# A recommender kernel with three attention layers: long VectorE and ScalarE operations one to a bank, and SyncE's program written by banks

## The chip, the cores and the metric

The kernel runs on all 8 cores of one Trainium2 chip; every core takes 256 of the 2048 samples and exchanges nothing with the others. The metric is the device time of the slowest core in microseconds (us). Engines are called by the names of the profile: PE (TensorE), DVE (VectorE), ACT (ScalarE), POOL (GpSimd) and SP (SyncE, which here only issues DMAs).

## What is computed

Per sample, 39 fields (13 dense values times an embedding, 26 rows gathered from tables) give 39 vectors of 64 numbers. Three attention layers with 8 heads run over the 39 fields, and two dense networks (2496 to 1024 to 512 to 256) run over the first and the last field vectors:

```
q, v   = x @ wq.T, x @ wv.T                 # per sample 39 x 64, 8 heads of 8
scores = q q^T / sqrt(8)                    # 39 x 39 per head: queries are also the keys
x      = relu(softmax(scores) v + x @ wr.T) # three layers
out    = sigmoid(x0 @ lin_w.T + dnn(x0) + att_dnn(x3))
```

## The kernel before, in words

**Tiles and units.** A core's samples are packed in 11 chunks (`CHUNKS`, ten of 24 samples and a smaller last one). A *unit* `u` is one chunk in one layer, 33 in all, and `start(u)` is the number of *parts* ahead of it: a unit has 16 parts, that of the last chunk 12. Three parts (`HALF`) fill one *bank* of PSUM, so there are 172 banks, and a unit is 5.33 banks long. In `attention_stage` every engine has its own hand-written loop over the bank number `b`; the functions `..._at(u)` say in which bank an engine takes up a step of unit `u`. PE goes by two banks at a time.

**One bank.** PE forms the scores (L535, six matmuls into `psS`), DVE takes the maximum (`m`, L642), DVE or POOL writes minus the maximum on a diagonal (`m_diag`, L332; every second bank on POOL at first, all of them from bank 42), PE adds it (L544, "the shift"), ACT takes the exponential (`e_sb`, L697), and PE mixes the values with it (L571, into `psO`). In PE's pair of banks `b`, `b+1` stand scores(b), shift(b-2), scores(b+1), shift(b-1), the mixing that is due, and after it the unit's own products. `psS` has four banks (`RING`): scores(b) waits for the exponential of b-4, and shift(b) for the maximum and the diagonal of b.

**The long steps of a unit.** For unit `u+2`: PE turns the gathered rows (L278, first layer only), ACT takes them into `x` (`act_take`, L299), ACT rounds them (`act_high`, two halves, L312), DVE writes the rest (`dve_low`, two halves, L318), PE projects to `q` and the residual (`pe_project`, L287, four matmuls into both banks of `psP`), ACT copies them out (`act_copy_qr`, L345) and issues two DMAs to a DRAM tensor `q_rows` (`write_q`, L247). SP reads them back as `q_bd` and `q_heads` in seven DMAs (`read_q`, L256 and L260) once `q_out` says that they are written and `s_done` says that the unit two before has left the buffer, which is when bank ceil(start(j-1)/3)-1 has its scores. For unit `u+1`, PE forms the values (`pe_values`, L293) and ACT spreads them (`spread`, three, L353). After a unit is mixed DVE transposes it out of PSUM (`dve_turn_mixed`, L359), takes reciprocals (L362), POOL normalizes (`pool_norm`, L365), DVE transposes back (`dve_turn_back`, L371), SP moves the result across partitions with six DMAs (`move_o`, L271; it waits for that transpose and for the add of the unit before), DVE adds the residual (`dve_add`, L375, waits for those DMAs in `o_in`), and ACT takes the relu into `x` (`act_relu`, L380). In the first layer SP also copies every chunk's `x` for the dense network (`pair_chunk`, four DMAs, L115 and L117).

**What sets the order.** `starting(u)` is true for the nine units whose successors are still gathered. SP's program has no banks: for each `u` it issues `move_o(u-2)`, `read_q(u+2)`, `pair_chunk(u+2)`; a wait in it holds all that follows. `units`, `LAG` and `add_at` place the add of unit k at bank ceil(start(k+3)/3)+1. In `dense_stage` the last heads' steps (banks 173 and on, `late_steps`) are put between the pieces of the dense network: `vector_heads` and `scalar_heads` are called there, too.

Of the kernel before, what the change touches and what calls it, by code (L numbers as in the profile page):

```python
# [30 lines left out]
PACK = 3  # L31
LANES = 4
PAIR = 4 * 16
# [86 lines left out]
def attention_stage(nc, keep, sem, a, filled, ident, lin_w, w_ring, w0_in, x_pair, x_paired):  # L120
# [34 lines left out]
    with ExitStack() as ctx:  # L155
# [83 lines left out]

        def pair_chunk(sp, c):  # L240
            for half in range(2):
                copy_pair(sp, x_pair[half], x[c].rearrange("p g s f -> p (g s f)"), half, PACK * filled[c] // 2,
                          PACK * G4 * c, F, x_paired[c % 2])

# [156 lines left out]
        assert banks * HALF == parts  # L401
        steps = -(-start(slots) // (2 * HALF)) * 2
        first = lambda u: layer(u) == 0

        def added(u):

            return u - LAG if 0 <= u - LAG < units else None
# [15 lines left out]
        def at(b, when):  # L423
            return next((u for u in range(first_slot, slots) if when(u) == b), None)


        edges = [start(u) for u in range(units + 1)]
        mixed_before = {b: 0 for b in range(first_step, 1, 2)}
        for b in range(0, steps, 2):
            done = mixed_before[b]  # L430
            target = min(max(HALF * (b - 2), 0), parts)
            mixed_before[b + 2] = min([e for e in edges if done < e] + [target, target]) if done < target else done

        cut = mixed_at(units - 1) + 1
        heads_cut = cut - 3
        late_steps = range(heads_cut, steps)

        def vector_heads(dve, b, part):

            u = at(b - 1, mixed_at)  # L440
            if part == 0 and u is not None and 0 <= u < units:
# [4 lines left out]
            u = at(b - 3, mixed_at)  # L446
            if part == 0 and u is not None and 0 <= u < units:
# [4 lines left out]
            u = at(b, add_at)  # L452
            k = None if u is None else added(u)
            if part == 1 and k is not None:
                dve.wait_ge(o_in, O_IN * (k + 1))
                if k:
                    dve.wait_ge(x_relued, k)
                dve_add(dve, k)

        def pool_heads(pool, b):  # L460
            u = at(b - 1, mixed_at)
            if u is not None and 0 <= u < units:
                pool.wait_ge(recip_done, u + 1)
                if u:
                    pool.wait_ge(turned_back, u)
                pool_norm(pool)

        def scalar_heads(act, b):
            u = at(b - 6, mixed_at)
            if u is not None and units - 2 <= u < units:  # L470
                move_o(act, u)
            u = at(b - 1, add_at)
            k = None if u is None else added(u)
            if k is not None:
                act.wait_ge(res_added, k + 1)
                if first(k):

                    act.wait_ge(x_paired[k % 2], PAIR * (k // 2 + 1))
                act_relu(act, x[k % X_RING], x_relued)
# [5 lines left out]
        with nc.Block() as block:  # L485
            @block.sync
            def _(sp):
# [38 lines left out]
            @block.tensor  # L526
            def _(pe):
# [21 lines left out]
                for b in range(first_step, cut, 2):  # L549
# [25 lines left out]
                    if due:  # L575
                        last.then_inc(mix_done, len(due))
                    u = at(b, values_at)
                    if u is not None and 0 <= u + 1 < units:

                        pe.wait_ge(qr_copied, 2 * min(u + (2 if starting(u) else 3), units))  # L580
                        pe_values(pe, u + 1, layer(u + 1))
                    u = at(b, project_at)
# [12 lines left out]
                    if u is not None and u + 2 < CHUNKS:  # L595
                        c = u + 2
                        if c:

                            pe.wait_ge(qr_copied, 2 * c)
                        pe.wait_ge(gathered[c % XT_RING], GATHER * (c // XT_RING + 1))  # L600
                        pe_turn(pe, c)

            @block.vector
            def _(dve):
# [32 lines left out]
                for b in range(cut):  # L637
# [13 lines left out]
                    if u is not None and 0 <= u < units:  # L651
# [3 lines left out]
                        dve_turn_mixed(dve)  # L655
                    u = at(b - 1, split_at)
                    if u is not None and u + 2 < units:
# [25 lines left out]
            def _(act):  # L683
# [7 lines left out]
                for b in range(first_step, cut):  # L691
                    k = b - 2
                    if 0 <= k < banks:
                        act.wait_ge(shifted, k + 1)
                        if k >= E_RING:
# [3 lines left out]
                          .then_inc(exp_done, 1)  # L699
                    u = at(b - 1, values_at)  # L700
                    if u is not None and 0 <= u + 1 < units:
# [11 lines left out]
                    u = at(b, split_at)  # L713
                    if u is not None and u + 2 < units:
# [8 lines left out]
                        act_high(act, u + 2)  # L723
                    u = at(b - 1, project_at)
                    if u is not None and u + 2 < units:
# [11 lines left out]
def dense_stage(nc, sem, a, out, K0, lin_w, w_ring, w0_in, wide, x_pair, x_paired, x_all, qr_all,  # L737
# [26 lines left out]
    with ExitStack() as ctx:  # L764
# [67 lines left out]
        def high_rows(act, n, part):  # L832
            t = n * TURNS + part
            q = part % Q
            if n == 0 and part == 0:
                for k in range(2):
                    act.wait_ge(x_paired[k], PAIR * len(range(k, CHUNKS, 2)))
            if n == 1 and part < Q:
# [309 lines left out]
```

## Time and profile before

| | |
|---|---|
| median of three runs | 605.56 us (605.38 to 606.49) |
| the profiled execution, its time | 605.18 us |
| its span (slowest core, 7) | 602.9 us |
| spans of cores 0 to 3 | 586.3, 581.4, 589.5, 580.8 us |
| spans of cores 4 to 7 | 595.7, 600.9, 600.8, 602.9 us |
| busy share of the span | PE 82%, weight loads 72%, DVE 65%, ACT 59%, POOL 44% |
| attention stage on core 7 | first maximum at 44.86 us, last (bank 171) at 411.13 us |

The profile shows one execution on its slowest core. "Busy" is the time in which an instruction ran; the share of an engine is a mean over stages with different limits, so the stages are to be looked at one by one. A row of the timeline is: start in us, length in us, engine, line, operation, written tile `<-` read tiles, shape, how many in a row, and in brackets how long the engine sat idle before it and what released it. SPq and ACTq rows are DMA issues on those queues.

### The profile page before, as it was taken

The page shows a single profiled execution, that of the slowest core. Times are in us where ns is not written, and L with a number is a line of the kernel's source. Part 1 is how long each engine was busy: PE and PEld are TensorE (multiplying, and loading weights), DVE is VectorE, ACT ScalarE, POOL GpSimd, SP SyncE. Part 2 cuts the span into 40 slices and gives each one's busy share as a digit, 9 for nine tenths or more (in the row PEclk, how much of TensorE's full clock was granted, in tenths as well). Part 3 has the DMA queues.
Part 4 walks back from the last instruction along what each step waited for, and adds up shares of the span by engine and source line. Part 5 has one row for each costly group of instructions (what it writes and reads, how often), then busy time and mean ns, then how long its engine had stood idle before and what let it go on. Part 6 is the DMA issues. An engine that isn't in the chain of part 4 may idle for free. (4 is left out here: it accounts for less than half of the span.)

```text
span 602.9 us, 16930 instructions; the slowest of 8 cores (580.8 to 602.9 us)
## 1 busy us (share of the span) xinstructions
PE 493.1 (82%) x6955; PEld 434.7 (72%) x6955; DVE 393.4 (65%) x536; ACT 355.9 (59%) x594; POOL 264.0 (44%) x254
## 2 busy tenths in 40 slices
PE   0228877768797999989999999994688998999996
PEld 0227766657576878777877888883687997799995
DVE  4415587587575887858797777765968968444430
ACT  2225546565565687867887878764943449344443
POOL 5835776676554666666666666664000000000000
PEclk9998999998987999999999999997699999899999
DMA  6415546556443445574444453530089688394000
GB/s 121 77 41 116 119 97 142 117 111 142 100 112 90 107 106 123 165 188 114 100 110 109 111 113 99 115 84 19 0 275 321 196 175 284 108 330 173 1 1 0
DMA packets 89839, 74.02 MB, mean 123 GB/s; under 512 B 63175, under 2 KB 80200, under 8 KB 87522
## 3 DMA queue, kind: packets, MB, share of 16 engines
q1 hardware_dynamic: 79682, 62.79, 40.5%
q10 hardware_dynamic: 7968, 8.39, 4.9%
q0 software_dynamic: 2112, 1.77, 1.9%
q8 instruction: 54, 0.88, 0.6%
q14 instruction: 23, 0.19, 0.1%
HBM read 47.91 MB, written 8.07 MB: 93 GB/s over the span
## 5 line engine op out<-in xcount | busy, mean ns | idle before, releaser
L332 POOL TENSOR_TENSOR m_diag<-m,minus_diag 117x468 fp32r<-117x468 f32 x151 | 161.4, 1078 | 129.4 <-DVE m L642 129.2
L535 PE MATMUL psS<-q_heads,q_bd 128*117 128x156 f32 x1032 | 177.3, 308 | 13.7 <-ACT e_sb L697 7.6
L535 PEld LDWEIGHTS psS<-q_heads,q_bd 128*117 128x117 f32 x1032 | 156.0, 186 | 23.6 <-ACT e_sb L697 10.8
L642 DVE TENSOR_REDUCE m<-psS 117x12 f32<-117x468 f32 x172 | 106.3, 624 | 64.2 <-PE psS L535 53.7
L960 PE MATMUL ps<-xT,w_part 128*128 128x256 f32 x960 | 125.5, 291 | 17.6 <-DVE w_part L887 15.4
L960 PEld LDWEIGHTS ps<-xT,w_part 128*128 128x128 f32 x960 | 120.0, 196 | 23.3 <-DVE w_part L887 16.3
L697 ACT ACTIVATE e_sb<-psS 117x468 f32<-117x468 f32 x172 | 91.5, 563 | 51.5 <-PE psS L544 28.4
L544 PE MATMUL psS<-m_diag,ones_block 117*117 117x468 f32 x172 | 83.7, 486 | 13.3 <-POOL m_diag L332 12.7
L236 POOL DMA_INDIRECT xt<-in_table,rows x66 | 69.9, 1060 | 20.0 <-issue 15.7
L353 ACT ACTIVATE v_sb<-psP,is_sample 117x512 f32<-117x512 f32 x99 | 60.8, 685 | 28.1 <-PE psP L293 19.4
L883 ACT ACTIVATE w_part<-w_ring 128x1280 fp32r<-128x1280 f32 x32 | 40.6, 1270 | 61.3 <-PE ps L960 54.1
L887 DVE TENSOR_TENSOR w_part<-w_ring,w_part 128x1280 fp32r<-128x1280 f32 x32 | 47.7, 1490 | 44.2 <-ACT w_part L883 44.0
L571 PEld LDWEIGHTS psO<-e_sb,v_sb 117*32 117x32 f32 x4128 | 48.5, 110 | 34.1 <-issue 31.6
L571 PE MATMUL psO<-e_sb,v_sb 117*32 117x39 f32 x4128 | 61.2, 203 | 10.6 <-issue 10.4
L318 DVE TENSOR_TENSOR x_part<-x,x_part 64x468 fp32r<-64x468 f32 x66 | 45.1, 684 | 34.5 <-ACT x_part L312 32.5
L287 PE MATMUL psP<-x_part,wqr_part 128*128 128x468 f32 x132 | 39.7, 426 | 28.9 <-DVE x_part L318 25.1
L345 ACT ACTIVATE qr<-psP 128x468 f32<-128x468 f32 x66 | 33.7, 563 | 32.7 <-PE psP L287 29.0
L375 DVE TENSOR_TENSOR o_dense<-o_dense,qr 64x936 f32<-64x936 f32 x33 | 49.7, 1506 | 2.4 <-DMA o_dense<-o_back 1.4
L287 PEld LDWEIGHTS psP<-x_part,wqr_part 128*128 128x128 f32 x132 | 24.2, 204 | 33.8 <-DVE x_part L318 26.1
L380 ACT ACTIVATE x<-o_dense 64x468 f32<-64x468 f32 x66 | 39.6, 600 | 14.7 <-DVE o_dense L375 14.2
L365 POOL TENSOR_TENSOR o_normed<-o_turned,recips 128x480 f32<-128x480 f32 x33 | 36.1, 1095 | 26.1 <-DVE recips L362 25.9
L544 PEld LDWEIGHTS psS<-m_diag,ones_block 117*117 117x117 f32 x172 | 31.6, 184 | 20.1 <-POOL m_diag L332 19.6
(61 smaller groups left out, 408.0 us busy)
## 6 DMA issues: line engine op xcount, KB each, us to landing
q_heads<-q_rows SPq DMA_DIRECT2D x132, 78.0 KB
w_ring<-in_dnn_w SPq DMA_DIRECT2D x8, 1280.0 KB, 12.4
w_ring<-in_att_w SPq DMA_DIRECT2D x8, 1280.0 KB, 14.6
q_rows<-qr ACTq DMA_DIRECT2D x66, 117.0 KB
q_bd<-q_rows SPq DMA_DIRECT2D x99, 78.0 KB
o_dense<-o_back SPq DMA_DIRECT2D x186, 39.0 KB
w_ring<-x SPq DMA_DIRECT2D x19, 117.0 KB
wide<-x SPq DMA_DIRECT2D x19, 117.0 KB
```

Of the source, the lines that this page charges most:

```text
L236: nc.gpsimd.indirect_dma_start(out=xt[c % XT_RING][:, g, half, :], out_offset=None, in_=a["table"], in_offset=bass.IndirectOffsetOnAxis(ap ...
L287: last = nc.tensor.matmul(psP[:, half, 0:XN], wqr_part[:, part, layer * P:(layer + 1) * P], x_part[:, half, :], start=(part == HI), stop=( ...
L332: engine.tensor_tensor(m_diag[:, b % RING], m[:, b % RING, :].unsqueeze(2).to_broadcast([T, HEADS, F]), minus_diag[0:T, :].unsqueeze(1).to ...
L353: nc.scalar.activation(dst, src, ACT.Copy, scale=is_sample[0:T, k:k + 1]).then_inc(v_spread, 1)
L375: nc.vector.tensor_tensor(flat(mixed), o_dense[E:P].rearrange("p s x -> p (s x)"), flat(qr[u % QR_RING][E:P]), ALU.add).then_inc(res_added, 1)
L535: last = nc.tensor.matmul(psS[0:T, b % RING, j * HC:(j + 1) * HC], q_bd[u % Q_RING][:, hf, g].rearrange("p s f -> p (s f)"), q_heads[u % Q ...
L544: nc.tensor.matmul(psS[0:T, b % RING, 0:HALF * HC], ones_block[0:T, 0:T], m_diag[:, b % RING].rearrange("p h f -> p (h f)"), start=False, ...
L571: last = nc.tensor.matmul(psO[32 * q:32 * q + 32, hf, g * F:(g + 1) * F], v_sb[:, u % V_RING, g % G4 * 2 + g // G4, hf * QUADS + q, :], e_ ...
L642: nc.vector.tensor_reduce(m[:, b % RING, :], psS[0:T, b % RING, 0:HALF * HC].rearrange("p (h f) -> p h f", h=HEADS), AX_X, ALU.max).then_i ...
L697: nc.scalar.activation(e_sb[:, k % E_RING].rearrange("p h f -> p (h f)"), psS[0:T, k % RING, 0:HALF * HC], ACT.Exp, scale=SCALE) \
L887: nc.vector.tensor_tensor(w_part[:, i % 2, LO, 0:chunks(i)], raw_piece(i), w_part[:, i % 2, HI, 0:chunks(i)].bitcast(F32), ALU.subtract).t ...
L960: last = nc.tensor.matmul(ps[:, tile % 4, 0:B], w_part[0:k, i % 2, wp, c - j * KH, :], xT[0:k, xp, c, :], start=(c == 0 and m == 0), stop= ...
```

## The change

The places of the steps are written anew. In the first nine units values are formed two banks earlier in some units and after the turn instead of ahead of it, they are spread one bank later, the projection stands at the second bank after the turn instead of the second or fourth, and the copy follows it. In the later units rounding (`high_at`) and `low_at` come two banks earlier than before or more (in bank `turn_at - 4`). `first_free` puts the transpose back, the add and the relu of a unit into the first bank that has no other long step of that engine. SP's program becomes a loop over banks: the move of unit k stands in `move_at(k)`, after the transpose back and the add before it, and the queries of unit j are read in bank `turn_at(j-1)`, ahead of a move that stands in a later bank. The add of k comes three banks or more after its move. The first layer's `x` is copied by two chunks at a time.

```diff
-        def pair_chunk(sp, c):
+        def pair_chunks(sp, c, last):
+            src = x_all[:, c:last + 1].rearrange("p c g s f -> p (c g s f)")
             for half in range(2):
...
-        values_at = lambda u: (start(u) + 2 if starting(u) else start(u + 1) - 6) // HALF // 2 * 2
-        turn_at = lambda u: (start(u) + 0) // HALF // 2 * 2
-        project_at = lambda u: (start(u) + (10 if starting(u) else 0)) // HALF // 2 * 2
-        split_at = lambda u: turn_at(u) + 1 if starting(u) else project_at(u) - (2 if u + 2 != CHUNKS else 1)
-        add_at = lambda u: -(-start(u) // HALF) + 1
+        turn_at = lambda u: start(u) // HALF // 2 * 2
+        values_at = lambda u: turn_at(u) if starting(u) else (start(u + 1) - 6) // HALF // 2 * 2
+        spread_at = lambda u: values_at(u) + (2 if starting(u) else 1)
+        high_at = lambda u: turn_at(u) + (1 if starting(u) else -4)
+        low_at = lambda u: high_at(u) + 1
+        project_at = lambda u: turn_at(u) + (2 if starting(u) else 0)
+        copy_at = lambda u: project_at(u) + 1
+        read_at = lambda u: turn_at(u + 1) if u >= 0 else project_at(u) + 3
...
+        on_vector = {mixed_at(u) for u in range(units)} | {low_at(u) for u in range(-2, units - 2)}
+        on_scalar = {w(u) for w in (spread_at, high_at, copy_at) for u in range(-2, units - 2)}
+        back_bank = [first_free(mixed_at(u) + 3, on_vector) for u in range(units)]
+        move_bank, add_bank, relu_bank = [], [], []
+        for u in range(units):
+            move_bank.append(max(back_bank[u], add_bank[-1] if u else 0) + 1)
+            add_bank.append(first_free(move_bank[u] + 3, on_vector))
+            relu_bank.append(first_free(add_bank[u] + 1, on_scalar))
...
-                for u in range(first_slot, units):
-                    if u >= 2:
-                        move_o(sp, u - 2)
-                    j = u + 2
+                for b in range(read_at(first_slot), cut - 3):
+                    u = at(b, move_at, all_units)
+                    if u is not None and u < units - 2:
+                        move_o(sp, u)
+                    u = at(b, read_at)
+                    j = units if u is None else u + 2
...
-                    if j < CHUNKS:
+                    if j < CHUNKS and (j % 2 == 1 or j == CHUNKS - 1):
...
-                        pair_chunk(sp, j)
+                        pair_chunks(sp, j - j % 2, j)
```

In PE's loop `pe_values` moves behind `pe_project` and `pe_turn`; DVE and ACT ask `low_at`, `high_at`, `spread_at`, `copy_at`, `back_at`, `add_at`, `relu_at` instead of the expressions above. Worked out from these functions, for a stretch of the second layer (a 16-bank pattern):

| unit k | move before (SP order) | move after | add before | add after | rounding before, after | projection |
|---|---|---|---|---|---|---|
| 11 | ahead of read 15 | bank 73, behind read 15 (bank 72) | 75 | 76 | 54, 52 | 56 |
| 12 | ahead of read 16 | 77, ahead of read 16 (78) | 80 | 82 | 60, 58 | 62 |
| 13 | ahead of read 17 | 83, ahead of read 17 (84) | 86 | 88 | 66, 64 | 68 |
| 14 | ahead of read 18 | 89, behind read 18 (88) | 91 | 92 | 70, 68 | 72 |

The same order (read of j = k+4 first, add three banks after the move) comes for k = 1, 7, 11, 14, 17, 21, 24 and 27. The rounding columns are `high_at(k)`, that is, of unit k+2. For ten units (k = 9, 10, 11, 14, 17, 20, 22, 24, 27, 30) it now stands in the bank of the projection of the unit before, whose input buffer it overwrites, so it waits for it.

## Rows read from the trace of the kernel before

**Rows 1.** Busy time by stage, core 7: PE, weight loads, DVE, ACT, POOL, clock, DMA share, GB/s

```profile
44.00:170.00 126.00, 98.34 (x1501) 84.41 (x1500) 81.82 (x116) 71.62 (x132) 79.51 (x75) 0.96 0.52 115
...
301.00:392.00 91.00, 86.09 (x1599) 73.98 (x1597) 72.81 (x104) 70.79 (x130) 59.63 (x58) 1.00 0.46 110
```

**Rows 2.** Waits of PE, 44 to 170 us: in total, times, longest

```profile
PE psO L571 <- issue: 10.4, 22, 1.2
PE psS L544 <- POOL m_diag L332: 6.7, 4, 2.8
PE psP L287 <- DVE x_part L318: 6.5, 3, 2.5
PE psS L535 <- ACT e_sb L697: 1.8, 2, 1.1
```

**Rows 3.** Waits of PE, 208 to 392 us

```profile
PE psS L535 <- ACT e_sb L697: 5.6, 8, 1.2
PE psS L544 <- POOL m_diag L332: 3.1, 6, 0.7
```

**Rows 4.** Timeline of the first layer, banks 44 to 46

```profile
159.89 1.93 DVE L318 TENSOR_TENSOR x_part<-x,x_part 64x468 fp32r<-64x468 f32 x2 [0.28 <-ACT x_part L312]
...
162.73 1.13 DVE L375 TENSOR_TENSOR o_dense<-o_dense,qr 64x936 f32<-64x936 f32 x1
...
165.51 0.52 PE L544 MATMUL psS<-m_diag,ones_block 117*117 117x468 f32 x1 [2.75 <-POOL m_diag L332]
```

**Rows 5.** Timeline of the first layer, banks 34 and 35

```profile
130.50 1.84 ACT L353 ACTIVATE v_sb<-psP,is_sample 117x512 f32<-117x512 f32 x3 [2.31 <-PE psP L293]
...
131.27 0.48 PE L544 MATMUL psS<-m_diag,ones_block 117*117 117x468 f32 x1
...
132.70 0.65 PE L571 MATMUL psO<-e_sb,v_sb 117*32 117x39 f32 x48
...
135.33 1.11 PE L287 MATMUL psP<-x_part,wqr_part 128*128 128x468 f32 x4 [1.97 <-DVE x_part L318]
```

**Rows 6.** Timeline, the start of unit 11: a move, then the reads

```profile
180.11 4.82 SPq L271 DMA_DIRECT2D o_dense<-o_back  x6
```

**Rows 7.** Timeline, the scores that waited for those reads

```profile
190.89 1.39 PE L535 MATMUL psS<-q_heads,q_bd 128*117 128x156 f32 x4 [3.68 <-DMA q_heads<-q_rows]
```

**Rows 8.** Timeline of the second layer around banks 73 to 77

```profile
220.46 3.63 SPq L271 DMA_DIRECT2D o_dense<-o_back  x6
...
223.58 1.05 PE L535 MATMUL psS<-q_heads,q_bd 128*117 128x156 f32 x6 [0.73 <-ACT e_sb L697]
...
224.72 2.32 SPq L256 DMA_DIRECT2D q_bd<-q_rows  x3
...
227.07 2.00 SPq L260 DMA_DIRECT2D q_heads<-q_rows  x4
...
230.49 0.63 DVE L642 TENSOR_REDUCE m<-psS 117x12 f32<-117x468 f32 x1
...
234.96 0.48 PE L544 MATMUL psS<-m_diag,ones_block 117*117 117x468 f32 x1
```

**Rows 9.** Timeline of the second layer: a move, and an add that waited for it

```profile
313.97 4.48 SPq L271 DMA_DIRECT2D o_dense<-o_back  x6
...
319.82 1.51 DVE L375 TENSOR_TENSOR o_dense<-o_dense,qr 64x936 f32<-64x936 f32 x1 [1.39 <-DMA o_dense<-o_back]
```

**Rows 10.** Groups of instructions, 60 to 420 us: busy us, mean ns of one, idle before

```profile
L332 POOL TENSOR_TENSOR m_diag<-m,minus_diag 117x468 fp32r<-117x468 f32 x148 | 158.5, 1081 | 115.3 <-DVE m L642 115.1
...
L697 ACT ACTIVATE e_sb<-psS 117x468 f32<-117x468 f32 x168 | 89.3, 563 | 49.4 <-PE psS L544 28.4 <-ACT qr L345 15.1 <-issue 4.7
...
L312 ACT ACTIVATE x_part<-x 64x468 fp32r<-64x468 f32 x58 | 34.2, 590 | 2.9 <-PE psP L287 1.7
L345 ACT ACTIVATE qr<-psP 128x468 f32<-128x468 f32 x60 | 30.6, 563 | 24.4 <-PE psP L287 24.2
```

**Rows 11.** The chain that ended last, where the dense stage begins

```profile
427.13 1.13 DVE o_dense L375
```

More of the change, by code:

```diff
@@ L238, in gather_one @@
                 in_offset=bass.IndirectOffsetOnAxis(ap=rows[:, n:n + 1], axis=0)).then_inc(gathered[c % XT_RING], 16)
-        def pair_chunk(sp, c):
+        def pair_chunks(sp, c, last):
+            src = x_all[:, c:last + 1].rearrange("p c g s f -> p (c g s f)")
             for half in range(2):
-                copy_pair(sp, x_pair[half], x[c].rearrange("p g s f -> p (g s f)"), half, PACK * filled[c] // 2,
-                          PACK * G4 * c, F, x_paired[c % 2])
+                copy_pair(sp, x_pair[half], src, half, PACK * (G4 * (last - c) + filled[last] // 2),
+                          PACK * G4 * c, F, x_paired[c // 2 % 2])
         def write_q(act, u):
@@ L401, in attention_stage @@
         assert banks * HALF == parts
-        steps = -(-start(slots) // (2 * HALF)) * 2
         first = lambda u: layer(u) == 0
-        def added(u):
-            return u - LAG if 0 <= u - LAG < units else None
         starting = lambda u: u + 2 < CHUNKS
-        values_at = lambda u: (start(u) + 2 if starting(u) else start(u + 1) - 6) // HALF // 2 * 2
-        turn_at = lambda u: (start(u) + 0) // HALF // 2 * 2
-        project_at = lambda u: (start(u) + (10 if starting(u) else 0)) // HALF // 2 * 2
@@ new lines, in attention_stage, with first_free @@
+        low_at = lambda u: high_at(u) + 1
+        project_at = lambda u: turn_at(u) + (2 if starting(u) else 0)
+        copy_at = lambda u: project_at(u) + 1
+        read_at = lambda u: turn_at(u + 1) if u >= 0 else project_at(u) + 3
+        mixed_at = lambda u: -(-(start(u + 1) + 2 * HALF) // (2 * HALF)) * 2 + 1
+        def first_free(bank, taken):
+            while bank in taken:
+                bank += 1
+            taken.add(bank)
+            return bank
+        on_vector = {mixed_at(u) for u in range(units)} | {low_at(u) for u in range(-2, units - 2)}
@@ new lines, in attention_stage @@
+        on_scalar = {w(u) for w in (spread_at, high_at, copy_at) for u in range(-2, units - 2)}
[5 more added lines that the diff above has]
+            relu_bank.append(first_free(add_bank[u] + 1, on_scalar))
+        back_at, move_at, add_at, relu_at = (
+            table.__getitem__ for table in (back_bank, move_bank, add_bank, relu_bank))
@@ L420, in attention_stage, with at @@
+        assert all(add_at(u) < copy_at(u + QR_RING - 2) for u in range(units - QR_RING))
         first_slot = -2
         first_step = turn_at(first_slot)
-        def at(b, when):
-            return next((u for u in range(first_slot, slots) if when(u) == b), None)
+        def at(b, when, own=range(first_slot, slots)):
+            return next((u for u in own if when(u) == b), None)
+        all_units = range(units)
         edges = [start(u) for u in range(units + 1)]
         mixed_before = {b: 0 for b in range(first_step, 1, 2)}
-        for b in range(0, steps, 2):
+        for b in range(0, -(-start(slots) // (2 * HALF)) * 2, 2):
@@ L432, in attention_stage @@
             mixed_before[b + 2] = min([e for e in edges if done < e] + [target, target]) if done < target else done
+        steps = relu_bank[-1] + 1
         cut = mixed_at(units - 1) + 1
@@ L438, in vector_heads @@
         def vector_heads(dve, b, part):
-            u = at(b - 1, mixed_at)
-            if part == 0 and u is not None and 0 <= u < units:
+            u = at(b - 1, mixed_at, all_units)
+            if part == 0 and u is not None:
                 dve.wait_ge(o_copied, u + 1)
@@ L445, in vector_heads @@
                 dve_recip(dve)
-            u = at(b - 3, mixed_at)
-            if part == 0 and u is not None and 0 <= u < units:
+            u = at(b, back_at, all_units)
+            if part == 0 and u is not None:
                 dve.wait_ge(normed, u + 1)
@@ L451, in vector_heads @@
                 dve_turn_back(dve)
-            u = at(b, add_at)
-            k = None if u is None else added(u)
+            k = at(b, add_at, all_units)
             if part == 1 and k is not None:
@@ L460, in pool_heads @@
         def pool_heads(pool, b):
-            u = at(b - 1, mixed_at)
-            if u is not None and 0 <= u < units:
+            u = at(b - 1, mixed_at, all_units)
+            if u is not None:
                 pool.wait_ge(recip_done, u + 1)
@@ L468, in scalar_heads @@
         def scalar_heads(act, b):
-            u = at(b - 6, mixed_at)
-            if u is not None and units - 2 <= u < units:
+            u = at(b, move_at, all_units)
+            if u is not None and u >= units - 2:
                 move_o(act, u)
-            u = at(b - 1, add_at)
-            k = None if u is None else added(u)
+            k = at(b, relu_at, all_units)
             if k is not None:
@@ L576, in _ @@
                         last.then_inc(mix_done, len(due))
[L577 to L581, printed above, removed]
                     u = at(b, project_at)
@@ L601, in _ @@
                         pe_turn(pe, c)
+                    u = at(b, values_at)
+                    if u is not None and 0 <= u + 1 < units:
+                        pe.wait_ge(qr_copied, 2 * min(u + (2 if starting(u) else 3), units))
+                        pe_values(pe, u + 1, layer(u + 1))
             @block.vector
@@ L836, in high_rows @@
                 for k in range(2):
-                    act.wait_ge(x_paired[k], PAIR * len(range(k, CHUNKS, 2)))
+                    act.wait_ge(x_paired[k], PAIR * len(range(k, -(-CHUNKS // 2), 2)))
             if n == 1 and part < Q:
```

11 lines of the change are left out of this document (6 added, 5 removed).

## The prediction

> **What bounds the kernel now.** I read the busy time by stage first. From 44 to 170 us, the first layer's 48 banks, PE is busy 98.3 of 126 us, 2.6 us a bank; from 301 to 392 us, 48 later banks, it is busy 86.1 of 91 us, 1.9 us a bank [rows 1]. No other engine comes near its stretch in either. So PE bounds, and what can be won is its idle time: some 28 us in the first layer, and only 5 us in 48 banks later on. PE's waits say who causes it. In the first layer it waits 6.7 us for diagonals, 6.5 us for the split input of the projection and 1.8 us for exponentials, 15.0 us together; another 10.4 us is "issue", waits for nothing that the profile shows, always within the mixing [rows 2]. Over the 96 banks from 208 to 392 us it waits 3.1 us for diagonals and 5.6 us for exponentials [rows 3]. The timeline shows how: at bank 45 DVE runs the split (1.93 us), the transpose back and the add (1.13 us) in one row before its next maximum, and PE stands 2.75 us at the shift [rows 4]. That is what the change goes at.
>
> **What is removed.**
>
> *First layer.* The row of long steps is broken up, so the 15.0 us of [rows 2] lose their cause. But the projection now always stands two banks after the turn, where before two units in three had four banks. At bank 34, one of those that stood there already, PE had mixed by 133.35 and waited until 135.33 [rows 5]: ACT had first spread the values (1.84 us), then taken and rounded the rows. After the change rounding comes first, and the spread follows the exponential of bank 32: the shift ends at 131.75, then 0.56 [rows 10] and 1.84 us, so both inputs are there at about 134.3. A wait of 1.0 us remains, in all nine units instead of three: 9.0 us comes back. Net 6.0 us. The "issue" idle is nobody's wait, and I leave it.
>
> *The reads of unit 11.* SP issued a move (180.11 to 184.93) ahead of them [rows 6], and PE stood 3.7 us before scores(57) [rows 7]. Now the read is first: 3.7 us. This one is the gain of the reading order.
>
> *Start.* ACT spreads unit 0's values after rounding unit 1: the 1.84 us of such a spread [rows 5] leave the path to the second projection: 1.8 us, on whose far side only the wait for unit 0's own reads may appear (so 0 to 1.8).
>
> *Later layers.* The maxima no longer stand behind transpose and split of one bank, and I count the 3.1 us of diagonals [rows 3] as gone. The 5.6 us for exponentials I leave: ACT's steps are spread, but their sum is the same, and three of them still stand in five banks.
>
> *Dense stage.* The add of unit 30 moves from step 173, where it lies on the chain that ended last (1.13 us) [rows 11], to step 176, beside matmuls: 1.1 us.
>
> Sum: 6.0 + 3.7 + 1.8 + 3.1 + 1.1 = 15.7 us.
>
> **What is added.**
>
> *A late add.* For eight units the read of unit k+4 stands ahead of the move of k. The read has to wait for the scores that free its buffer. Take k = 11: scores(73) end at 224.63, the read starts at 224.72 and is issued by 229.07; before the change, the move had gone already at 220.46 [rows 8]. Now it follows the read, taking 3.63 [rows 8] to 4.48 us [rows 9], so it is issued by 232.7 to 233.5. It lands 1.37 us after its last issue: 318.45 to 319.82, where an add waited for one [rows 9]. So the data is there at 234.1 to 234.9. DVE reaches the add, behind maximum 76, at 231.1 [rows 8], and waits 3.0 to 3.8 us. Behind it in DVE's queue is maximum 77, and for that wait POOL's diagonal and PE's shift. The add ends 1.13 us on [rows 4], at 235.2 to 236.0; maximum 0.63, diagonal 1.08 [rows 10]: 236.9 to 237.7. The shift of bank 77 ran at 234.96 [rows 8]. PE loses 2.0 to 2.8 us, say 2.4, and seven such units 16.8 us. For k = 1 two chunks' pair copies stand between read and move as well; the move is 4.3 + 2.4 + 3.7 us behind (2.4 us for four copies is my estimate, at the 0.6 us that one of the move's six issues takes), against three banks of 2.6 us: 3.0 us. Together 19.8 us. Bounds: zero, if PE's lead over DVE covers it (the wait of 1.39 us [rows 9] did cost PE nothing), and 3.8 us each, 30 us, if nothing does.
>
> Of the landing the Trainium skill (page "DMA: Bandwidth & Descriptors", section "Anatomy of one DMA — SWDGE (gpsimd) path") states a fixed cost of about 2.0 us a DMA, most of it after the last byte. By that figure each late add would come 0.6 us later, an estimate of 5 us more in all and some 618 us; this case's trace has 1.37 us [rows 9], on SP's queue, and I take that.
>
> *A new wait of ACT.* For ten units the rounding waits for the projection of the unit before, which PE does last in its pair of banks. Behind it in ACT's queue stands the exponential that scores three banks on need. After the projection ACT needs 2 x 0.59 + 0.56 = 1.74 us [rows 10] and a signal; PE's scores and shift take 1.05 + 0.48 = 1.53 us [rows 8, 5]. PE waits 0.3 us each: 3.0 us. Bounds: nothing, and 1.2 us each if the copy after it (2 x 0.56 us [rows 10]) is in the way of the next exponential too, 12 us.
>
> *Pair copies* by two chunks are the same bytes in half the issues, beside other work: nothing; in SP's queue they cost only what stands above. If that cover goes, a pair's 2.4 us lie ahead of a move. The computation and its instructions on PE, DVE, ACT and POOL are the same in number.
>
> **The sum.** 19.8 + 3.0 - 15.7 = +7.1 us. The profiled execution took 605.2 us, so 612.3; the median of the runs shown is 0.4 above it: 612.7 us.
>
> **Rivals.**
>
> *Late adds are covered (faster).* Place: banks 76, 92, 108 and so on. PE runs two banks ahead of DVE's maxima; if the wait at the add stays under some 1.9 us, as a quicker landing or quicker issues would make it, PE hardly notices. At 0.5 us each, eight cost 4 us, and the ACT wait none: 605.6 - 15.7 + 4 = 593.9 us. For it: [rows 9] show 1.39 us of DVE waiting at no price. Against it: by [rows 8] the wait is over 3 us, and 3.9 us of DVE work in one row cost 2.75 us in [rows 4]. The same end is reached if the 9.0 us that I put back in the first layer don't come. Chance 0.34.
>
> *ACT's wait grows (slower still).* Rounding, copy and relu follow each other within five banks around those ten units, and the second exponential is late too: 0.9 us more for each, 612.7 + 9 = 621.7 us. For it: exponentials are the larger wait of the later layers [rows 3]. Against it: the maximum of them is 1.2 us. Chance 0.09.
>
> *It does nothing.* If PE's idle time is only moved, from diagonals behind splits to diagonals behind adds, unit by unit: 605.6 us. Chance 0.07; a measurement of this kernel tells some 0.2% (1.2 us) from no change.
>
> **How the numbers follow.** The forecast, with 0.50, has its own range of 607 to 620 us (1.2 to 3.8 us an add, start gain nothing or full). With 0.09 for the third case slower has 0.59, same 0.07, faster 0.34. The range for eight in ten goes from 593, where the covered case lies, to 621.
>
> **What would show it.** Right: DVE waits of 3 us and more for `o_dense<-o_back` ahead of eight adds, each followed by a PE wait for a diagonal of 2 to 3 us; later layers at 1.95 to 2.0 us a bank; the first layer shorter, with projection waits of about 1 us in nine units; no wait for reads at unit 11. The prediction is wrong if DVE's waits at adds sum to less than some 10 us, or if the first layer falls by 20 us or more: then the rival with the covered adds holds.

## The result and the profile after

The changed kernel takes **686.28 us** (median of 4 runs, 682.27 to 691.69) against 606.02 us for the kernel before, run beside it: ratio 1.1329, interval 1.1287 to 1.1372. It is 80 us slower. Slower was forecast, with 7 us.

The changed kernel's page first: its span on the slowest core, core 5, then the busy time of the engines, then two groups (the columns are those of [rows 10]).

```profile
span 680.2 us, 16905 instructions; the slowest of 8 cores (662.7 to 680.2 us)
...
PE 520.7 (77%) x6955; PEld 453.3 (67%) x6955; DVE 390.5 (57%) x536; ACT 357.3 (53%) x594; POOL 273.3 (40%) x254
...
L561 PE MATMUL psS<-m_diag,ones_block 117*117 117x468 f32 x172 | 88.0, 511 | 54.3 <-POOL m_diag L333 47.6
...
L372 DVE STREAM_TRANSPOSE o_back<-o_normed 128x640 f32<-128x640 f32 x33 | 27.7, 840 | 70.6 <-DMA o_dense<-o_back 70.3
```

The kernel before, for comparison:

```profile
PE 493.1 (82%) x6955; PEld 434.7 (72%) x6955; DVE 393.4 (65%) x536; ACT 355.9 (59%) x594; POOL 264.0 (44%) x254
```

DVE, ACT and POOL do what they did before. Two things are new. DVE stands 70.3 us ahead of the transpose back, L372, waiting for the DMAs of the move. And PE, with the same 6955 matmuls, is busy 27.6 us longer. The waits by releaser (total, times, longest, in us), of the changed kernel's PE and then its DVE:

```profile
PE psS L561 <- POOL m_diag L333: 47.6, 17, 9.7
...
PE psS L552 <- ACT e_sb L714: 18.5, 38, 0.9
...
PE psS L552 <- DMA q_heads<-q_rows: 8.9, 7, 2.2
PE psS L561 <- DVE m_diag L333: 6.6, 2, 5.9
```

```profile
DVE o_back L372 <- DMA o_dense<-o_back: 70.3, 14, 10.6
...
DVE x_part L319 <- ACT x_part L313: 29.9, 16, 2.7
```

And the same kinds in the kernel before, over its whole span (PE waits there for no diagonal of DVE's), with its DVE wait for the move:

```profile
PE psS L544 <- POOL m_diag L332: 12.7, 15, 2.8
...
PE psS L535 <- ACT e_sb L697: 7.6, 11, 1.2
PE psS L535 <- DMA q_heads<-q_rows: 5.9, 4, 3.7
```

```profile
DVE o_back L371 <- DMA o_dense<-o_back: 6.4, 4, 3.1
```

The last row is one to look at twice: the transpose back waited for moves in the kernel before already (3.1 of the 6.4 us in the dense stage). The prediction did not have it among its rows.

PE waits 81.6 us for diagonals, exponentials and reads where it waited 26.2, so 55.4 us more. With the 27.6 us of longer busy time that is 83.0, against 77.3 us between the two spans (680.2 and 602.9); the rest goes the other way elsewhere. The sum therefore closes, within 6 us, on two items: waits, of whose increase three quarters are for diagonals (54.2 against 12.7 us), and slower matmuls. The second shows in the busy time by stage. Banks 64 to 111 run from 218 to 348 us in the changed kernel and from 208 to 301 us in the kernel before (columns as in [rows 1]):

```profile
218.00:348.00 130.00, 97.45 (x1598) 81.63 (x1598) 72.01 (x104) 71.98 (x131) 64.46 (x57) 0.88 0.41 93
```

```profile
208.00:301.00 93.00, 86.06 (x1597) 74.06 (x1595) 71.00 (x102) 70.48 (x130) 59.74 (x58) 1.00 0.55 134
```

These 48 banks take 130 us instead of 93, 2.7 us a bank, where 1.95 to 2.0 us were forecast for the later layers. The granted clock fell from 1.00 to 0.88, and a matmul record costs 61 ns where it cost 54 (97.45/1598, 86.06/1597).

The timeline tells what happens, again and again. It is the changed kernel around bank 74, where the transpose back of unit 12 stands (columns: start, duration, instruction, and in brackets the idle time before it and its releaser):

```profile
237.95 2.66 SPq L257 DMA_DIRECT2D q_bd<-q_rows  x3
...
240.65 2.02 SPq L261 DMA_DIRECT2D q_heads<-q_rows  x4
...
242.77 3.64 SPq L272 DMA_DIRECT2D o_dense<-o_back  x6
...
247.83 0.85 DVE L372 STREAM_TRANSPOSE o_back<-o_normed 128x640 f32<-128x640 f32 x1 [6.63 <-DMA o_dense<-o_back]
...
248.60 0.61 DVE L659 TENSOR_REDUCE m<-psS 117x12 f32<-117x468 f32 x1
...
249.29 1.42 POOL L333 TENSOR_TENSOR m_diag<-m,minus_diag 117x468 fp32r<-117x468 f32 x1 [7.03 <-DVE m L659]
...
250.76 0.74 PE L561 MATMUL psS<-m_diag,ones_block 117*117 117x468 f32 x1 [5.73 <-POOL m_diag L333]
...
251.69 1.12 DVE L376 TENSOR_TENSOR o_dense<-o_dense,qr 64x936 f32<-64x936 f32 x1
```

SP reads for unit 15, then moves unit 11, as the prediction had it. But the engine that feels it is not the add, which runs almost four microseconds after the move has landed and waits for nothing. It is the **transpose back of the next unit**: there is one buffer `o_back`, and DVE may not write unit 12 into it before unit 11 has been moved out. That transpose stands in DVE's queue ahead of the add, and ahead of the maximum whose diagonal PE needs. PE uses up the scores it has in hand and then stands 5.73 us; its next shift takes 0.74 us where 0.48 is usual [rows 8].

The longest of the fourteen waits has one thing more:

```profile
283.02 0.42 SPq L107 DMA_DIRECT2D w_ring<-in_dnn_w  x1
...
286.86 0.59 SPq L272 DMA_DIRECT2D o_dense<-o_back  x1
...
293.95 0.85 DVE L372 STREAM_TRANSPOSE o_back<-o_normed 128x640 f32<-128x640 f32 x1 [10.62 <-DMA o_dense<-o_back]
...
296.88 0.74 PE L561 MATMUL psS<-m_diag,ones_block 117*117 117x468 f32 x1 [9.72 <-POOL m_diag L333]
```

Here SP issued a weight tile of 1280 KB for the dense stage just ahead of the move. The DMA view has that transfer landing 9.5 us after its issue. The move's last issue is over at 287.45 and its data is there at 293.95, 6.5 us on, where bank 74's took 1.42 us.

### The profile page after: what moved, and what is told of

It reads as the page before. It is cut to its first block and busy times, and to the rows that moved or that the text cites. A ratio compares the mean times of both kernels' runs of the same rounds, so it can differ in the third digit from the quotient of the medians.

```text
span 680.2 us, 16905 instructions; the slowest of 8 cores (662.7 to 680.2 us)
## 1 busy us (share of the span) xinstructions
PE 520.7 (77%) x6955; PEld 453.3 (67%) x6955; DVE 390.5 (57%) x536; ACT 357.3 (53%) x594; POOL 273.3 (40%) x254
## 5 line engine op out<-in xcount | busy, mean ns | idle before, releaser
L552 PE MATMUL psS<-q_heads,q_bd 128*117 128x156 f32 x1032 | 185.9, 317 | 28.2 <-ACT e_sb L714 18.5
L552 PEld LDWEIGHTS psS<-q_heads,q_bd 128*117 128x117 f32 x1032 | 160.8, 193 | 46.6 <-ACT e_sb L714 30.2
L714 ACT ACTIVATE e_sb<-psS 117x468 f32<-117x468 f32 x172 | 94.9, 563 | 103.8 <-PE psS L561 85.4
L977 PE MATMUL ps<-xT,w_part 128*128 128x256 f32 x960 | 128.1, 294 | 18.4 <-DVE w_part L904 16.9
L561 PE MATMUL psS<-m_diag,ones_block 117*117 117x468 f32 x172 | 88.0, 511 | 54.3 <-POOL m_diag L333 47.6
L588 PEld LDWEIGHTS psO<-e_sb,v_sb 117*32 117x32 f32 x4128 | 51.3, 115 | 35.7 <-issue 34.4
L588 PE MATMUL psO<-e_sb,v_sb 117*32 117x39 f32 x4128 | 64.4, 209 | 10.2 <-issue 10.1
L372 DVE STREAM_TRANSPOSE o_back<-o_normed 128x640 f32<-128x640 f32 x33 | 27.7, 840 | 70.6 <-DMA o_dense<-o_back 70.3
L319 DVE TENSOR_TENSOR x_part<-x,x_part 64x468 fp32r<-64x468 f32 x66 | 47.6, 721 | 34.6 <-ACT x_part L313 29.9
L366 POOL TENSOR_TENSOR o_normed<-o_turned,recips 128x480 f32<-128x480 f32 x33 | 45.2, 1370 | 25.9 <-DVE recips L363 25.0
L313 ACT ACTIVATE x_part<-x 64x468 fp32r<-64x468 f32 x66 | 38.9, 589 | 26.0 <-PE psP L288 24.8
L376 DVE TENSOR_TENSOR o_dense<-o_dense,qr 64x936 f32<-64x936 f32 x33 | 47.3, 1433 | 1.8 <-ACT x L381 1.1
## 6 DMA issues: line engine op xcount, KB each, us to landing
w_ring<-in_att_w SPq DMA_DIRECT2D x8, 1280.0 KB, 14.2
```

What stands on the lines that cost most here:

```text
L319: last = nc.vector.tensor_tensor(x_part[own_rows(1 - half), half, :], x[u % X_RING][own_rows(half)].rearrange("p g s f -> p (g s f)"), x_p ...
L552: last = nc.tensor.matmul(psS[0:T, b % RING, j * HC:(j + 1) * HC], q_bd[u % Q_RING][:, hf, g].rearrange("p s f -> p (s f)"), q_heads[u % Q ...
L561: nc.tensor.matmul(psS[0:T, b % RING, 0:HALF * HC], ones_block[0:T, 0:T], m_diag[:, b % RING].rearrange("p h f -> p (h f)"), start=False, ...
L588: last = nc.tensor.matmul(psO[32 * q:32 * q + 32, hf, g * F:(g + 1) * F], v_sb[:, u % V_RING, g % G4 * 2 + g // G4, hf * QUADS + q, :], e_ ...
L714: nc.scalar.activation(e_sb[:, k % E_RING].rearrange("p h f -> p (h f)"), psS[0:T, k % RING, 0:HALF * HC], ACT.Exp, scale=SCALE) \
L977: last = nc.tensor.matmul(ps[:, tile % 4, 0:B], w_part[0:k, i % 2, wp, c - j * KH, :], xT[0:k, xp, c, :], start=(c == 0 and m == 0), stop= ...
```

## The experiments

Each ratio is against the kernel before, run beside it on the same chip (its medians there are 606 to 609 us). Read with the ratio 1.1329, 1 point is 6.1 us. The edits are against the changed kernel unless said otherwise.

**Reads two banks later, so that moves come first again.**

```diff
-        read_at = lambda u: turn_at(u + 1) if u >= 0 else project_at(u) + 3
+        read_at = lambda u: turn_at(u + 1) + 2 if u >= 0 else project_at(u) + 3
```

> The changed kernel with one edit: SP reads a unit's queries two banks later (turn_at(u+1) + 2), so that every move of unit k stands again ahead of the read of k+4; all other places are the changed ones. Theory A (the order of reads and moves is the whole loss: DVE's transpose back of the next unit waits in front of o_back for a move that stands behind a read): the 67.7 us of DVE waits for o_dense<-o_back in front of o_back fall below 15 us and the time comes back to 595 to 615 us. Theory B (the new places of rounding, split, projection or add cost the time): it stays over 650 us. In between, say 630 us, both have a part.

643.07 us, ratio 1.0568 (1.0507 to 1.0629). 46 of the 80 us are given back (13.3 points less 5.7), by a move of the reads alone. 34 us remain, so neither theory holds alone. The waits of PE and DVE on its slowest core say what they are:

```profile
PE psS L552 <- DMA q_heads<-q_rows: 22.7, 15, 3.5
PE psS L552 <- ACT e_sb L714: 17.2, 34, 1.3
...
PE psS L561 <- POOL m_diag L333: 14.2, 11, 3.6
```

```profile
DVE x_part L319 <- ACT x_part L313: 32.3, 16, 3.6
DVE o_back L372 <- DMA o_dense<-o_back: 27.2, 12, 4.6
```

The diagonals are back at 14.2 us (12.7 before); the exponentials stay at 17.2, and for the reads, which now come late, PE waits 22.7.

**A second buffer for the transpose back,** from unit 13 on, in the space of the gathered `x`, which is done with by then. The transpose then waits for the move of the unit before the last, and the add's own wait becomes visible.

```diff
+    o_back = [keep("o_back", [P, HALVES, HB])[:],
+              xt_all[:, 0:2].rearrange("p s g b e -> p (s g b e)")[:, 0:HALVES * HB].rearrange("p (h b) -> p h b", h=HALVES)]
+    TWO_FROM = 12
+    back_of = lambda u: o_back[u % 2 if u > TWO_FROM else 0]
...
-                    dve.wait_ge(o_in, O_IN * u)
-                dve_turn_back(dve)
+                    dve.wait_ge(o_in, O_IN * (u - 1 if u > TWO_FROM else u))
+                dve_turn_back(dve, u)
```

> The changed kernel, its order of reads and moves kept, but from unit 13 on the transpose back writes into one of two buffers by turns, so that it waits for the move of the unit before the last. Of the eight late moves five (k = 14, 17, 21, 24, 27) then no longer hold a transpose. Theory A (the wait in front of the transpose back is what costs): the waits in front of o_back after 250 us disappear and the time falls by 20 to 40 us, to 645 to 665 us. Theory C (what the prediction charged, the add that waits for the late move, takes its place as soon as the transpose is free): DVE waits of 3 to 4 us appear in front of the add L376's line, and the time falls by under 15 us, to over 671 us.

666.29 us, ratio 1.0934 (1.0863 to 1.1006): 24 us better than the changed kernel. DVE's waits on its slowest core (in this kernel L376 is the transpose back, L380 the add; `xt` is the second buffer):

```profile
DVE o_back L376 <- DMA o_dense<-o_back: 34.9, 7, 9.2
...
DVE o_dense L380 <- DMA o_dense<-xt: 10.0, 4, 4.2
DVE o_dense L380 <- DMA o_dense<-o_back: 9.0, 2, 5.5
```

The transposes still stand 34.9 us, those of the units that have one buffer. Where there are two, the wait has passed to the adds: 19.0 us in six, five of them of 2.7 to 5.5 us. One of them in the timeline:

```profile
452.13 4.31 SPq L276 DMA_DIRECT2D o_dense<-xt  x6
...
457.80 1.13 DVE L380 TENSOR_TENSOR o_dense<-o_dense,qr 64x936 f32<-64x936 f32 x1 [4.20 <-DMA o_dense<-xt]
...
460.59 0.47 PE L567 MATMUL psS<-m_diag,ones_block 117*117 117x468 f32 x1 [2.46 <-POOL m_diag L337]
```

That is the prediction's late add near its predicted price: 3.0 to 3.8 us at the add and 2.4 us of PE were forecast, 4.20 and 2.46 stand here. At the other four PE stands 2.3, 2.5, 3.0 and, behind the longest, 5.3 us. So the second buffer exchanges a larger wait for the smaller one behind it.

**Only the order, on the kernel before:** for the eight units that the prediction names, the move is issued behind the read and nothing else is touched. No add, rounding or copy changes place.

```diff
-                    if u >= 2:
+                    behind = u - 2 in (1, 7, 11, 14, 17, 21, 24, 27)
+                    if u >= 2 and not behind:
                         move_o(sp, u - 2)
...
+                    if behind:
+                        move_o(sp, u - 2)
```

> The kernel before with one edit: for k = 1, 7, 11, 14, 17, 21, 24, 27 SP issues the move of unit k behind the read of unit k+4 instead of ahead of it. Theory A (order alone): 660 to 690 us, with DVE waits for o_dense<-o_back of 60 us or more. Theory B (the new places are what costs): under 625 us.

675.18 us, ratio 1.1092 (1.1001 to 1.1183): 66 us for eight exchanges in one queue. DVE's waits:

```profile
DVE o_back L371 <- DMA o_dense<-o_back: 63.6, 9, 13.7
```

Eight of the nine stand at the transposes behind the exchanged moves, 6.0 to 7.9 us each, and the longest, 13.7 us, is again the one behind a weight tile (issued at 279.56 in this trace, the move from 280.08); the ninth is in the dense stage, as before. This is the mechanism alone, on the kernel that had run in 606 us. It is not the same schedule as the changed kernel's: there fourteen moves stand behind a read, and ten of the waits are over 3 us.

**Both edits,** reads later and two buffers.

> Both edits on the changed kernel: reads two banks later and two buffers for the transpose back from unit 13 on. Theory A: with the moves ahead of the reads hardly a transpose waits, so the second buffer adds little: within 4 us of the run with the reads later. If the moves still come late against the transposes, it is faster by more than 4 us.

637.08 us, ratio 1.0493 (1.0421 to 1.0565). The second buffer seems to add some 4 us of gain to the later reads: the intervals of the two ratios overlap, though the four times of each kernel do not (634 to 640 us, 641 to 645 us). Of the 24 us it brought by itself most is therefore gained by the order already. 30 us still remain. In this trace PE waits 29.9 us for reads and 18.5 us for exponentials, and only 4.6 us for diagonals.

**Rounding back in its old bank,** together with the later reads:

```diff
-        high_at = lambda u: turn_at(u) + (1 if starting(u) else -4)
+        high_at = lambda u: turn_at(u) + (1 if starting(u) else -2 if u + 2 != CHUNKS else -1)
```

> The changed kernel with the reads two banks later, and rounding and split of the later units back in their old banks (two banks ahead of the projection). The run with the reads later took 643 us, some 34 us over the kernel before. Theory H (the rounding that waits for the projection of the unit before): DVE's waits of 2.5 to 2.7 us for x_part and PE's of 0.87 us for exponentials go, and the time falls by 9 to 20 us, to 623 to 634 us. Theory M (the late moves): it stays within 5 us of 643.

620.33 us, ratio 1.0178 (1.0131 to 1.0225). DVE's wait for ACT at the split falls from 32.3 to 7.2 us, PE's for exponentials from 17.2 to 6.8:

```profile
PE psS L552 <- ACT e_sb L714: 6.8, 14, 1.2
```

**Transpose back, move, add and relu in their old banks,** together with the later reads and the new, early rounding:

```diff
-        back_bank = [first_free(mixed_at(u) + 3, on_vector) for u in range(units)]
-        move_bank, add_bank, relu_bank = [], [], []
...
+        back_bank = [mixed_at(u) + 3 for u in range(units)]
+        move_bank = [back_bank[u] + (1 if u < units - 2 else 3) for u in range(units)]
+        add_bank = [-(-start(u + LAG) // HALF) + 1 for u in range(units)]
+        relu_bank = [b + 1 for b in add_bank]
```

> The changed kernel with the reads two banks later, and transpose back, move, add and relu in their old banks. Theory M (an add that stands later holds the next move, since a move waits for the add before it, and with it the transpose after and the reads behind it in SP's program): DVE's 27 us of waits for o_back and PE's 22.7 us for the reads fall to under 12 us each and the time falls by 15 to 28 us, to 615 to 628 us. Theory H: within 5 us of 643.

619.92 us, ratio 1.0186 (1.0141 to 1.0232). The waits for reads and for the move fall (22.7 to 5.2, 27.2 to 9.1 us); those for exponentials stay:

```profile
PE psS L550 <- DMA q_heads<-q_rows: 5.2, 6, 1.6
...
PE psS L550 <- ACT e_sb L712: 17.1, 30, 2.0
```

**Both of these edits.** What is left of the change is the first layer's places, the copies by two chunks and the reads by banks.

> Both at once: what is left of the change are the places in the first layer (values, spread, projection) and the copies of x by two chunks. The prediction gave these 6.0 us in the first layer, 1.8 at the start, and nothing for the copies: 598 us if it was right in that; 606 if they do nothing; over 612 if they cost, too.

606.57 us, ratio 0.9964 (0.9926 to 1.0002). Nothing that can be told from no change is left. The two edits gave 24 and 23 us by themselves, together 37: the early rounding costs 13 us without the late adds, the late adds 13 without it, and 10 us are owed to both. PE's waits in the first layer, 41 to 170 us, are the counterpart of [rows 2]:

```profile
PE psP L288 <- DVE x_part L319: 4.4, 6, 1.0
...
PE psS L559 <- POOL m_diag L333: 2.4, 6, 0.6
PE psP L288 <- ACT v_sb L354: 2.3, 3, 1.1
PE psS L550 <- ACT e_sb L712: 1.8, 3, 1.4
```

**Early rounding alone, on the kernel before:**

```diff
-        split_at = lambda u: turn_at(u) + 1 if starting(u) else project_at(u) - (2 if u + 2 != CHUNKS else 1)
+        split_at = lambda u: turn_at(u) + 1 if starting(u) else turn_at(u) - (4 if u + 2 != CHUNKS else 1)
```

> The kernel before with rounding and split two banks earlier in the later units (turn_at - 4; the first of them stays), nothing else. The prediction charged 0.3 us for each of ten units and bounded it with 1.2 us: 3 us, at most 12 us slower, against up to 3 us gained at splits that share a bank with a transpose. Theory H: 9 to 20 us slower, 615 to 626 us. Theory M: 603 to 609 us.

620.75 us, ratio 1.0194 (1.0146 to 1.0241): 12 us.

**Copies by single chunks** as before, with the old banks of the later steps (SP calls `pair_chunks(sp, j, j)` for every chunk, with the semaphores to match).

> The kernel with the first layer's new places only (as in the run of that name), and in it the copies of x by single chunks as before: what is left of the change are values, spread and projection of the first nine units. If the copies by two cost or gain nothing, within 3 us of that run (606.6 us). If the larger copies hold SP's queue or the DMA engines, it is faster than it by more than 3 us.

604.38 us, ratio 0.9986 (0.9952 to 1.0019). With 0.9964 for its counterpart the copies cost and bring nothing that shows, in a kernel whose moves stand ahead of the reads.

**The old banks and the second buffer.**

> The same kernel (first layer's new places only) with two buffers for the transpose back from unit 13 on. Its DVE waits for o_back are 6.0 us, 3.6 of them in the dense stage, and they hide behind PE's lead: same as that run within 3 us, if the one buffer is no limit where the moves come ahead of the reads; 3 to 6 us faster if it is.

602.56 us, ratio 0.9936 (0.9900 to 0.9973): 4 us faster than before, the best version of the study. Against the same kernel with one buffer (0.9964) it is 2 us, which the intervals do not tell apart. PE's waits for diagonals are 7.1 us over the whole span, 12.7 before.

**Reads at the first bank of the next unit, as the change has them, with the old banks of all the rest.**

```diff
+        high_at = lambda u: turn_at(u) + (1 if starting(u) else -2 if u + 2 != CHUNKS else -1)
...
+        move_bank = [back_bank[u] + (1 if u < units - 2 else 3) for u in range(units)]
```

> The changed kernel with rounding, transpose back, move, add and relu in their old banks, but the reads at the first bank of the next unit, where the change puts them. With the moves one bank after the transpose no move stands behind the read of four units on any more. If it is the order of read and move that costs, and not the bank of the read, this runs as the one with the reads two banks later: 603 to 610 us. If the read's bank itself costs, over 620 us.

605.56 us, ratio 0.9955 (0.9912 to 0.9997). The reads' bank, to which 46 us had been put down by the first experiment, costs nothing here. With a move one bank after its transpose, no move is left standing behind a read that waits. The 46 us belong to the pair: a read that waits for scores, and a move late enough to be queued behind it.

## Why the prediction was right and wrong

**The direction was right, and its cause was half seen.** That the reads wait for scores, that moves would stand behind them in SP's queue, and that DVE would then stand ahead of the maxima, all happened, and the order alone makes the kernel 66 us slower.

**The step that failed is "A late add".** It followed the semaphore `o_in` to one of its waiters, the add. A second one waits for it, `dve_turn_back`: the transpose of unit k+1 into the single `o_back` waits for the move of k. The change puts that transpose before the add and the move hard against it. The step had DVE wait 3.0 to 3.8 us, at eight adds; in the trace it waits 5.0 us on average (70.3/14), up to 10.6, at the transpose, and the add waits for nothing but relu's input:

```profile
L376 DVE TENSOR_TENSOR o_dense<-o_dense,qr x33: 1119/1130/3482, 80.1 to 552.6; 64x936 f32<-64x936 f32 x33
its engine sat idle before it (us, times) until:
  ACT x L381: 1.1, 1
```

The price formed for the add was sound, and the two-buffer kernel shows it; it was the price of the second waiter in the queue. The step put 19.8 us into the sum; moving the reads behind the moves again gives 46 us back, and the exchange alone costs 66. (For unit 1 its own terms give 2.6 us, 10.4 less 7.8, where 3.0 was put; that changes nothing.)

**The count was off as well.** The prediction counts eight units whose move stands behind the read. Worked out again from the functions that place the steps there are fourteen: 1, 4 to 9, 11, 14, 17, 20, 21, 24 and 27. The trace bears this out: thirteen of its waits stand at the transposes right behind these moves, all but the one behind the move of unit 5, and the fourteenth wait (2.6 us) is in the dense stage. Ten are over 3 us. The six units 4, 5, 6, 8, 9 and 20 were charged nothing.

**The landing was right.** The move's last issue is over at 246.41 (242.77 + 3.64), the transpose starts at 247.83: 1.42 us, beside the 1.37 us that the prediction took from [rows 9]. The Trainium skill (page "DMA: Bandwidth & Descriptors", section "Anatomy of one DMA — SWDGE (gpsimd) path") has about 2.0 us of fixed cost for a DMA of that path; these moves, on SP's queue, take less in the trace, 1.42 us. Behind a weight tile neither holds (6.5 us), and that tiles lie ahead of moves was in no step.

**The new wait of ACT was mis-sized.** 0.3 us in ten units, 3.0 us, were charged; by itself early rounding costs 12 us, which is the upper bound given (12) and what the rival "ACT's wait grows" has with its 9 us on top of 3. The timeline of the kernel with later reads shows one such place:

```profile
314.40 1.12 PE L288 MATMUL psP<-x_part,wqr_part 128*128 128x468 f32 x4
...
315.56 1.20 ACT L313 ACTIVATE x_part<-x 64x468 fp32r<-64x468 f32 x2 [1.95 <-PE psP L288]
316.78 0.56 ACT L714 ACTIVATE e_sb<-psS 117x468 f32<-117x468 f32 x1
316.79 1.29 DVE L319 TENSOR_TENSOR x_part<-x,x_part 64x468 fp32r<-64x468 f32 x2 [2.52 <-ACT x_part L313]
317.39 1.07 PE L552 MATMUL psS<-q_heads,q_bd 128*117 128x156 f32 x6 [0.85 <-ACT e_sb L714]
```

ACT waits 1.95 us for the projection, and two engines pay: PE 0.85 us for the exponential behind it, DVE 2.52 us at the split, with its maxima behind that. The second was not in the step, though `x_part` is what DVE's split waits for.

**The slower clock was charged to nobody.** 27.6 us of the 80 are in PE's busy time. The trace shows when: PE's nine longest stands in the attention stage, 3.1 to 9.7 us each, all have the granted clock on the lower of its two levels (1.2 GHz, 0.50) from within the stand, or from its end, until after it. Here are the low stretches around the two stands shown above, 245.03 to 250.76 us and 287.15 to 296.88 us:

```profile
247.30:254.00 6.70, 3.24 (x42) 2.75 (x43) 6.12 (x8) 0.56 (x1) 3.58 (x3) 0.50 0.01 3
291.70:301.70 10.00, 4.82 (x48) 4.33 (x49) 6.24 (x8) 1.94 (x4) 4.15 (x3) 0.50 0.04 14
```

In all, 89 us of this core's attention stage lie on the lower level, and 17 us in the kernel before. So the stands seem to cost PE a second time, at the matmuls behind them; that the stand brings the clock down rests on this order in time, and no run tests it by itself.

**The gains.** The wait for reads at unit 11 [rows 7] is gone, as forecast: the seven waits for reads that are left are of 2.2 us at most, and the first after 100 us comes at 237.08. In the kernel with the old later banks, banks 48 to 63 around unit 11's scores took 35.9 us on the mean of the eight cores against 38.5 before; the moves stand ahead of the reads there, so these 2.6 us are not shown to be the reading order's.

The first layer did not get shorter. In that kernel the waits of [rows 2] that were to go are 4.4 + 2.4 + 2.3 + 1.8 = 10.9 us instead of 15.0 on the core profiled. The waits for the projection came back as forecast in nine places, of 1.1 us at most and 6.7 us together. But waits for the gathered rows grew (3.2 against 1.7 us), and PE was busy longer, at a granted clock of 0.90, where [rows 1] have 98.34 us of 126 at 0.96:

```profile
41.40:169.80 128.40, 103.10 (x1489) 88.68 (x1490) 79.44 (x116) 72.20 (x133) 79.81 (x75) 0.90 0.53 119
```

One core alone decides nothing here: the 48 banks took from 112.6 to 128.4 us on the eight cores of this kernel. On their mean they took 122.5 us against 120.8 before, and PE was idle for 24.7 of them against 23.9. So the net 6.0 us did not arrive because the idle time of the first layer did not fall; which wait took the place of which stays open.

The 1.8 us at the start can't be told in a first maximum that stood at 31.9 to 41.3 us on the eight cores of the changed kernel, against 32.6 to 44.9 before. The 3.1 us of diagonals in the later layers did not go either: with the old later banks PE waits 5.0 us for them from 206 to 395 us. The dense stage's 1.1 us do not show: PE's longest wait there is 10.5 us, as before. The pair copies cost nothing where the moves stand ahead of the reads. In the changed kernel the four copies of chunks 4 and 5 stand between the read and the move of unit 1, from 95.41 to 98.57 us, 3.2 us where the prediction took 2.4, and the transpose behind that move waits 8.72 us.

**The rivals.** "Late adds are covered" fell, although the sign named for it (under 10 us of waits at the adds) came true: the adds are covered, but because the transpose ahead of them has waited already. "It does nothing" fell. "ACT's wait grows" was true and costs 12 us alone, 24 where the adds are late too.

**How the 80 us divide** (ratios times 606): 46 us go with the read ahead of the late move, 13 with early rounding, 13 with late adds and moves, 10 with these two together, and 2 us are gained by the rest, if anything is. The parts depend on each other, so another order of undoing would divide them otherwise; the 46 us are net of the 22.7 us that PE then waits for the later reads. The slower clock is contained in these parts.

## What to carry to other kernels

When a change delays a producer, list every wait on its semaphore, those that only free a buffer too, and take the one that comes first in its engine's queue: a single buffer makes the next unit's writer that one. In a queue that issues in program order, a step that waits must not stand ahead of one that another engine's queue is blocked on; a move put right behind its transpose was immune to where the reads stood. Before a long step is given a quieter bank, price what stands behind its own input's wait: here the new places brought 2 us at best, and those that made waits cost some 82.

## What the runs showed of the hardware

- Two queue entries changed in order eight times cost 66 us of 606. SP is busy issuing for 8 us of a unit (2.66 + 2.02 + 3.64 us for thirteen DMAs above), and a unit of the later layers took some 10 us in the kernel before, so a step put behind another is late by whole microseconds though the bytes are few.
- Behind a 1280 KB weight tile, 0.42 us to issue, the move on the same queue came in 5.1 us later than usual (6.5 and 1.42 us after its last issue). The kernel before has moves behind both tiles too, and they came in 4.7 and 5.1 us after theirs; there the transpose came late enough to wait only 0.34 and 0.23 us, so this delay had been there all along, covered. That the tile is what holds the move was not tested by itself.
- The nine longest stands of PE in the changed kernel, 3.1 to 9.7 us, each came with the lower level of the granted clock. The shift right behind a stand took 0.74 us on the lower level, behind the stands of 5.73 and 9.72 us, and 0.48 us on the upper one. Over the banks with the long stands the mean granted clock was 0.88, and 1.00 over the same banks without them.
